# A graph-convolution stage after a state-space recurrence becomes part of the recurrence's stage

## The diff under test

The GCN stage is removed as a stage and its work is written, unrolled, into the recurrence stage. The rows x2 of chunks 4 to 6 are scaled and split where they lie after their store; those of chunks 0 to 3 are loaded back from DRAM at the start of the last chunk; those of chunk 7 are split at the end. GpSimd does the scaling and the low part, ScalarE the high part. TensorE does 4 tiles of column 0 in chunk 6 and 20 in chunk 7, between the states, and 6 of column 1 ahead of the last output; the rest follows, and it reads the adjacency bytes where they are. Three PSUM banks take the sums in turn and three the outputs. The own rows are added from the fp16 parts with an 8-bit identity. The scores are two products and a reduction on VectorE. The diff is cut to its core.

```diff
+        s1c, s12, coe, Dc = kept["s1c"], kept["s12"], kept["coe"], kept["Dc"]
+        Ds = a.sb("Ds", [P, TILES], F32)
+        ident8 = a.sb("ident8", [P, P], F8)
+        x2_back = [half_of[:, d, :].rearrange("p (b f) -> p b f", b=BLOCKS)
+                   for half_of in (dt[0], du[0]) for d in range(D)]
+        W2, bias2 = hT[0][:, 0:P], hT[0][:, P:2 * P]
+        a3 = hT[0][:, 2 * P:4 * P].rearrange("p (f c) -> p c f", c=2)
+        gax = [X[0][:, d, :] for d in range(2)]
+        gy, gres = ([X[k][:, d, :].rearrange("p (b f) -> p b f", b=BLOCKS) for d in range(2)] for k in (1, 2))
+        weighed = X[3][:, :, :].rearrange("p d (b f) -> p d b f", b=BLOCKS)
+        row = sz[0:TILES, 0, 0:P]
...
+        sums = [ps_ax[:, :], ps_B[:, :], dA[:, 0, :]]
+        outs = [dA[:, 2, :], ps_y[:, 0, :], ps_y[:, 1, :]]
...
+        EARLY = {STATE * (STEPS - 2) + n: [16 + n - 2] for n in range(2, 6)}
+        EARLY.update({STATE * (STEPS - 1) + n: tiles for n, tiles in
+                      ((0, [20, 21]), (1, [22, 23]), (7, [0, 1]), (8, [2, 3]), (9, [4, 5]), (10, [6, 7]), (11, [8, 9]),
+                       (12, [10, 11]), (13, [12, 13]), (14, [14]), (15, [15]))})
+        BACK_SCALE, BACK_HIGH, BACK_LOW = (2, 3, 5, 7), (4, 5, 7, 9), (4, 6, 9, 10)
+        FIRST_TILE = [16] + [0] * (STEPS - 1)
...
+        SPLITS = (4, 5, 0, 1, 2, 3, 6)
+        TAIL = STEPS - 1
...
+                if c - 1 in (4, 5, 6):
+                    sp.wait_ge(x2_split, split_count(c - 1))
...
+            def load_back():
+                sp.wait_ge(dA_ready, D * STATE * TAIL)
+                sp.wait_ge(B_used, STATE * TAIL)
+                sp.wait_ge(x2_stored, 16 * 4)
+                for j in range(4):
+                    sp.dma_start(x2_back[j], rows("x2", j)).then_inc(x2_loaded[j], 16)
...
+            def load_last_weights():
+                sp.wait_ge(z_done, D * TAIL)
+                sp.dma_start(W2, dram["W2"]).then_inc(w2_loaded, 16)
...
+            def load_residual(c):
+                if c >= 2:
+                    sp.wait_ge(g_res_used, c - 1)
+                sp.dma_start(gres[c % 2], rows("x2", c)).then_inc(g_res_loaded[c % 2], 16)
...
+                if c == TAIL and n == 0:
+                    load_back()
+                if c == TAIL and n == 3:
+                    load_last_weights()
             load_x(STEPS - 1)
+            sp.wait_ge(X_used, UNITS)
+            for c in range(2):
+                load_residual(c)
             store_x(STEPS - 1)
             sp.wait_ge(x2_stored, 16 * STEPS)
+            for c in range(STEPS):
+                if c + 2 < STEPS:
+                    load_residual(c + 2)
+                sp.wait_ge(x3_ready, c + 1)
+                sp.dma_start(rows("x3", c), gy[c % 2]).then_inc(x3_stored[c % 2], 16)
...
+            def scale_x2(j):
+                if j < 4:
+                    pool.wait_ge(x2_loaded[j], 16)
+                else:
+                    pool.wait_ge(x2_stored, 16 * (j + 1))
+                if j == 4:
+                    pool.wait_ge(Ds_ready, 1)
+                here = slice(BLOCKS * j, BLOCKS * (j + 1))
+                pool.tensor_tensor(x2_of(j), x2_of(j), bcast_cols(Ds[:, here], FEAT), ALU.mult).then_inc(x2_scaled, 1)
+            def split_low_part(j):
+                pool.wait_ge(x2_hi, split_count(j))
+                here = slice(BLOCKS * j, BLOCKS * (j + 1))
+                pool.tensor_tensor(Gx[:, here, 1, :], x2_of(j), Gx[:, here, 0, :], ALU.subtract).then_inc(x2_split, 1)
+            def root(c):
+                pool.wait_ge(g_var, c + 1)
+                pool.tensor_tensor(h_rstd[:, :, 1], h_rstd[:, :, 0], half[:, 0:BLOCKS], ALU.pow).then_inc(g_root, 1)
...
+                if n == 11 and c - 1 in (4, 5, 6):
+                    scale_x2(c - 1)
+                if n == 13 and c - 1 in (4, 5, 6):
+                    split_low_part(c - 1)
+                if c == TAIL and n in BACK_SCALE:
+                    scale_x2(BACK_SCALE.index(n))
+                if c == TAIL and n in BACK_LOW:
+                    split_low_part(BACK_LOW.index(n))
...
+                elif c == TAIL and q % 2 == 1:
+                    mm.then_inc(Gx_free, 1)
...
+            def neighbours(c, tiles):
+                for i in tiles:
+                    j = i // BLOCKS
+                    if j < TAIL:
+                        pe.wait_ge(x2_split, split_count(j))
+                    else:
+                        pe.wait_ge(x2_last, 1)
+                    first = i == FIRST_TILE[c]
+                    if first and c == 0:
+                        pe.wait_ge(ax_ready, STEPS)
+                    if first and c == 1:
+                        pe.wait_ge(B_used, UNITS)
+                    if first and c == 2:
+                        pe.wait_ge(scanned, D * UNITS)
+                    if first and c >= 3:
+                        pe.wait_ge(gax_ready, c - 2)
+                    for k in range(2):
+                        pe.matmul(sums[c % 3], Gx[:, i, k, :], adj_u8[:, i, nodes(c)].bitcast(F8),
+                                  start=(first and k == 0), stop=False)
+            def own(c):
+                for b in range(BLOCKS):
+                    for k in range(2):
+                        mm = pe.matmul(sums[c % 3][:, b * P:(b + 1) * P], Gx[:, BLOCKS * c + b, k, :], ident8[:, :],
+                                       start=False, stop=(b == BLOCKS - 1 and k == 1))
+                mm.then_inc(gcn_done, 1)
+            def weigh(c):
+                pe.wait_ge(gax_ready, c + 1)
+                if c == 0:
+                    pe.wait_ge(w2_loaded, 64)
+                if c >= 3:
+                    pe.wait_ge(g_taken, c - 2)
+                for b in range(BLOCKS):
+                    mm = pe.matmul(outs[c % 3][:, b * P:(b + 1) * P], gax[c % 2][:, b * P:(b + 1) * P], W2,
+                                   start=True, stop=True)
+                mm.then_inc(g_out, 1)
...
+                if m in EARLY:
+                    neighbours(0, EARLY[m])
             for m in range(UNITS - LAG, UNITS):
                 add(m)
+            neighbours(1, range(0, 6))
             output(STEPS - 1, None)
+            neighbours(0, range(24, 28))
+            neighbours(1, range(6, 28))
+            neighbours(2, range(0, 8))
+            neighbours(0, range(28, TILES))
+            own(0)
+            neighbours(1, range(28, TILES))
+            own(1)
+            neighbours(2, range(8, 16))
+            weigh(0)
+            neighbours(2, range(16, 24))
+            weigh(1)
+            neighbours(2, range(24, TILES))
+            own(2)
+            for c in range(3, STEPS):
+                neighbours(c, range(0, 8))
+                weigh(c - 1)
+                neighbours(c, range(8, TILES))
+                own(c)
+            weigh(STEPS - 1)
+            pe.wait_ge(scores_ready, STEPS)
+            pe.transpose(work[0:TILES, 0:P], s1c, ident[:, :]).then_inc(row_done, 1)
...
+            def split_high_part(j):
+                if j == 4:
+                    act.wait_ge(Gx_free, 5)
+                act.wait_ge(x2_scaled, split_count(j))
+                act.activation(Gx[:, BLOCKS * j:BLOCKS * (j + 1), 0, :], x2_of(j), ACT.Copy).then_inc(x2_hi, 1)
+            def split_tail():
+                act.drain()
+                for b in range(BLOCKS):
+                    i = BLOCKS * TAIL + b
+                    act.activation(Gx[:, i, 0, :], xt[:, b, :], ACT.Copy, scale=Ds[:, i:i + 1]).then_inc(x2_last_hi, 1)
+            def keep_sum(c):
+                act.wait_ge(gcn_done, c + 1)
+                if c >= 2:
+                    act.wait_ge(g_out, c - 1)
+                act.activation(gax[c % 2], sums[c % 3], ACT.Copy, scale=1.0 / SCALE).then_inc(gax_ready, 1)
...
+                if n == 12 and c - 1 in (4, 5, 6):
+                    split_high_part(c - 1)
+                if c == TAIL and n in BACK_HIGH:
+                    split_high_part(BACK_HIGH.index(n))
             normalize_x(STEPS - 1)
+            split_tail()
+            act.wait_ge(w2_loaded, 64)
+            act.activation(coe[:, 0, :], coe[:, 0, :], ACT.Exp, scale=-1.0).then_inc(temp_exp, 1)
+            for c in range(STEPS):
+                keep_sum(c)
+            act.wait_ge(row_done, 1)
+            act.activation(row, work[0:TILES, 0:P], ACT.Copy).then_inc(row_ready, 1)
...
-def gcn_stage(nc, kept, dram):
...
-            with sp.Fori(0, STEPS) as c:
-                for g in range(GROUPS):
-                    if g == SLOTS - 1:
-                        sp.wait_ge(ax_ready, c + 1)
-                    else:
-                        sp.wait_ge(adj_used, c * (GROUPS - 1) + (g + GROUPS - SLOTS + (g < SLOTS)))
-                    sp.dma_start(stage[:, g % SLOTS, :, :],
-                                 adj_u32[:, GROUP * g:GROUP * (g + 1), bass.ds(c * QU, QU)])\
-                        .then_inc(adj_staged[g % SLOTS], 16)
...
-            def gcn(c, g, first):
```

(169 more changed lines are left out.)

172 lines of the change are left out of this document (removed).

## The computation

```python
x = _layernorm(x + L0(x, adj, ...))        # attention
x = _layernorm(x + L1(x, adj, ...))        # gcn + recurrence over the nodes: gives x2
x = _layernorm(x + L2(x, adj, W, b))       # gives x3
x = _layernorm(x + L3(x, h0, a, temp, adj, 1))

def L2(input, adj, W, b):
    A = adj + jnp.eye(adj.shape[0], dtype=adj.dtype)
    D = 1.0 / jnp.sqrt(jnp.sum(A, axis=1))
    A = A * D[:, None] * D[None, :]
    support = input @ W
    out = A @ support
    return jax.nn.relu(out + b)

def L3(x, h0, a, temp, adj, l):
    feat_1 = x @ a[:Fdim]
    feat_2 = x @ a[Fdim:]
    e = jax.nn.leaky_relu(feat_1 + feat_2.T, ALPHA)
    ...
```

## Where the time went without the edit

| | before |
|---|---|
| time, median of 3 runs | 1585.38 us (1584.19 to 1587.15) |
| profiled execution, its own time | 1589.44 us |
| its span in the trace | 1587.9 us |
| mean granted TensorE clock | 0.946 of full |
| TensorE matmul busy | 1355.5 us (85%) |
| VectorE busy | 1129.9 us (71%) |
| ScalarE busy | 987.1 us (62%) |
| GpSimd busy | 503.2 us (32%) |

### Profiler output for the unedited kernel

One profiled execution on the slowest core, in us unless ns is written; L12 is line 12 of the kernel. 1 busy time (PEld: TensorE's weight loads), 2 busy tenths in 40 slices (PEclk: granted clock), 3 DMA queues, 4 the chain that ended last, 5 costly groups with the idle time before them and its releaser, 6 DMA issues. The chain is left out here.

```text
span 1587.9 us, 25652 instructions
## 1 busy us (share of the span) xinstructions
PE 1355.5 (85%) x8532; PEld 911.6 (57%) x8532; DVE 1129.9 (71%) x2153; ACT 987.1 (62%) x1665; POOL 503.2 (32%) x437
## 2 busy tenths in 40 slices
PE   4899999588998898999776399957999993899996
PEld 4688788233434343443322155536788883788885
DVE  5766576459989898998999422238676665777876
ACT  5787786257675766767664200017887864888873
POOL 1011000228797877879877112110000000000000
PEclk8999999789999999999999699978999996999998
DMA  9999900202222212222222355521001001112121
GB/s 123 113 116 118 110 20 27 77 28 67 72 69 60 85 54 82 68 66 75 66 81 83 107 163 165 166 75 54 20 20 40 20 26 55 47 42 57 33 60 34
DMA packets 157314, 112.87 MB, mean 71 GB/s; under 512 B 8089, under 2 KB 136129, under 8 KB 157249
## 3 DMA queue, kind: packets, MB, share of 16 engines
q1 hardware_dynamic: 122336, 89.03, 19.7%
q0 software_dynamic: 34864, 23.07, 13.9%
q10 hardware_dynamic: 48, 0.02, 0.0%
HBM read 134.87 MB, written 10.78 MB: 92 GB/s over the span
## 5 line engine op out<-in xcount | busy, mean ns | idle before, releaser
L1706 DVE TENSOR_TENSOR_SCAN mamba_X<-mamba_dA,mamba_state,mamba_X 128x512 f32<-128x512 f32 x256 | 317.0, 1272 | 22.9 <-ACT mamba_dA L1522 18.8
L1191 POOL TENSOR_TENSOR mamba_X<-mamba_X,mamba_C 128x1024 f32<-128x1024 f32 x128 | 301.6, 2356 | 23.4 <-DMA mamba_C<-scratch_dt 6.5
L1328 PE MATMUL mamba_y<-mamba_X,kept_ident 128*128 128x512 f32 x512 | 252.8, 617 | 21.3 <-DVE mamba_sz L1658 12.5
L479 PE MATMUL gat_bank<-gat_G,gat_m 128*128 128x259 f16 x2048 | 234.8, 278 | 23.1 <-DVE gat_G L752 15.4
L479 PE MATMUL mix_bank<-mix_G,mix_m 128*128 128x256 f16 x2048 | 228.0, 275 | 29.0 <-DVE mix_G L752 25.8
L479 PE MATMUL spread_bank<-spread_G,spread_m 128*128 128x260 f16 x2048 | 232.0, 276 | 19.3 <-DVE spread_G L752 15.9
L479 PEld LDWEIGHTS gat_bank<-gat_G,gat_m 128*128 128x128 fp8e4 x2048 | 201.4, 99 | 56.4 <-issue 20.6
L479 PEld LDWEIGHTS mix_bank<-mix_G,mix_m 128*128 128x128 fp8e4 x2048 | 201.3, 99 | 55.6 <-issue 27.6
L479 PEld LDWEIGHTS spread_bank<-spread_G,spread_m 128*128 128x128 fp8e4 x2048 | 199.3, 98 | 51.8 <-issue 16.1
L1522 ACT ACTIVATE mamba_dA<-mamba_dt,mamba_A 128x512 f32<-128x512 f32 x256 | 170.0, 682 | 87.2 <-DVE mamba_X L1706 86.1
L513 ACT ACTIVATE mix_m<-mix_s_now,last_s 128x512 int8<-128x512 f32 x256 | 161.2, 711 | 30.1 <-PE mix_bank L479 15.3
(11 more groups left out here) (322 smaller groups left out, 1568.5 us busy)
## 6 DMA issues: line engine op xcount, KB each, us to landing
mamba_C<-scratch_dt SPq DMA_DIRECT2D x128, 256.0 KB, 3.2
gcn_stage<-kept_adj SPq DMA_DIRECT2D x64, 256.0 KB, 2.7
kept_adj<-in_adjT POOLq DMA_DIRECT2D x7, 2048.0 KB, 43.9
spread_xt<-scratch_x SPq DMA_DIRECT2D x12, 256.0 KB, 3.8
mix_xt<-scratch_feat SPq DMA_DIRECT2D x12, 256.0 KB, 4.7
kept_adj<-in_xT SPq DMA_DIRECT2D x4, 512.0 KB, 6.4
kept_adj<-in_adjT POOLq DMA_DIRECT2D x4, 512.0 KB, 14.3
gat_xt<-in_x SPq DMA_DIRECT2D x8, 256.0 KB, 9.6
```

What stands on the lines that cost most here:

```text
L479: mm = pe.matmul(bank[2 * b + k][:, 0:part_width(k, wide)], mask, Gw[k][:, GROUP * g + t, :], start=(g == 0 and t == 0), stop=(g == GROUPS ...
L1191: pool.tensor_tensor(x, x, per_tile(C[m % CRING][:, :]), ALU.mult).then_inc(hC_ready, 1)
L1328: mm = pe.matmul(ps_y[:, d, :], ident[:, :], X[m % XRING][:, d, :], start=(n == 0), stop=(n == STATE - 1))
L1706: dve.tensor_tensor_scan(x[:, d, :], dA[:, i % ARING, :], x[:, d, :], state[:, n, d:d + 1], ALU.mult, ALU.add).then_inc(scanned, 1)
```

## Timing with the edit

Faster: a run takes 3.0% less time than it did.

The changed kernel took 1536.93 us (median of 4 runs, 1533.67 to 1541.05); the kernel before took 1584.79 us (4 runs, 1582.11 to 1587.15). The ratio is 0.970, 95% interval 0.967 to 0.973: 48 us faster.

What follows compares the result with a forecast made beforehand. VectorE bounds the recurrence's last chunk, TensorE the GCN stage. Output at 886 us plus 97.6, 15.2 and 0.7 gives 999.5; plus 12.7, the next stage begins near 1012, 51 us earlier: 1585.4 - 51 = 1534 us, range 1524 to 1547.

Steps and rivals of the forecast that it cites:

- the removed start-up: Gap between TensorE's last output matmul and the first sum; said to hold all of the idle, half-clock 890 to 900 us.
- 24 tiles fit between the states for nothing: Recurrence: 24 of the 256 tile pairs move into units that VectorE bounds.
- The sums at 0.216 us each: GCN stage on TensorE: 226 tiles left x 2 x 0.216 = 97.6 us.
- 15.2 us for the own rows and weights: GCN stage on TensorE: about 1.9 us per chunk for own rows and weights, 15.2 us in all.
- The end (last weights to next stage): Last weights to next stage's first matmul: 13.8 us before, less 4.0 us TensorE work, plus 2.9 us on VectorE: 12.7.
- the delay of the recurrence: Recurrence's output: 3 us added for ten GpSimd passes, 1 MB reloaded and six tiles ahead, from near 883 to 886.
- The feared side: TensorE's clock stays at half level through the unbroken sums: 98 us more, about 1632 us; slower given 0.03.

## Afterwards

### Why the prediction was right

The forecast was 1534 us, between 1524 and 1547; 1536.9 us was measured. It added three stretches of TensorE's time: the recurrence's last output matmuls end at 886 us, 113.5 us of sums, own rows and weights follow, and 12.7 us later the next stage begins, 51 us earlier than before. In the profiles it begins 49 us earlier.

**The main cause** is that TensorE, which bounds the graph-convolution stage, no longer waits and no longer does what others can do. Between the recurrence's last unit and the next stage's first matmul there were 191.74 us before and 135.26 us after, 56.5 us less. Four parts were undone one by one:

- the 30 tiles of sums in time that VectorE bounded, or ahead of the last output: putting them behind it cost 11.9 us;
- sums that need not wait for x2 to be normalised and stored: making them wait, on top of the first, cost 10.0 us, 8.1 us idle and 1.8 us because sums after the idle time ran at the half clock;
- scores off TensorE: computing them there again cost 10.5 us, 1.26 us for each of seven columns in the trace and most of the rest at the end;
- three PSUM banks in turn for the sums: making five columns wait for the copy of the column ahead, as one bank requires, cost 4.7 us, 0.94 us a column. The old stage shows this wait in seven columns, 6.6 us by that rate.

That is 39 us, of which the runs measured 37.

The other 17.5 us were not undone by a run and are read from traces. Before, 24.3 us passed from the start of the last output matmuls (880.80) to the first sum (905.14); in the run whose sums wait for the store it was 10.2 us. The 14.2 us between are the barrier (the reload begins at 892.21) and what SP issues after it: eight loads of x2 until 898.67, four small loads, and only at 901.18 the staging DMA that released the first sum. The first two fp16 parts had been ready at 897.05, so it was the place of the staging DMA in SP's queue that TensorE waited for last. That issuing it first would have won part of this in the old kernel is likely and not tested. The own rows take 0.45 us a column instead of about 0.9 us, 3.6 us in all. The sum is 56.8 us against 56.5 us measured. A column by itself agrees: it takes 17.77 - 15.15 = 2.62 us less, and scores, own rows and the wait for the copy are 1.26 + 0.45 + 0.94 = 2.65 us.

**Point by point.** That the removed start-up holds all of 890 to 900 us, with no TensorE work, was right: after the change the same window is 10.00 us busy at full clock. That 24 tiles fit between the states for nothing was right within 1 us: the last chunk took 57.7 us in the changed kernel and 56.9 to 57.0 us in three other runs that keep these sums, against 56.9 us in the two without them. The sums at 0.216 us each were right, and 15.2 us for the own rows and weights were too high: from the end of the last output matmuls (891.4) to the last weights' end (1000.6) 109.2 us passed, where 97.6 + 15.2 + 0.7 = 113.5 us had been forecast, since own rows and weights together take 0.45 + 0.89 = 1.34 us a column from start to start, and 1.9 us had been put in. The Trainium skill, "TensorE: Matmul & The Clock Gate", section "Wait — 56ns, not 53.3ns?", puts 512-column matmuls at full clock 215.7 ns apart. This trace agrees: (10.52 - 3.62) / 32 = 215.6 ns. The end (last weights to next stage) was forecast at 12.7 us and took 13.2 us.

**The term that was mis-sized** is the delay of the recurrence. The forecast added 3 us, for ten GpSimd passes in the last chunk, the reload of 1 MB and six tiles ahead of the output. It was 8.6 us: the output matmuls ended at 891.4 us, where they had ended at 882.9 and 886 was forecast. But the last chunk, where all ten passes and the reload lie, cost 0.8 us at most: it took 56.9 to 57.0 us in the five other runs that had the same passes there, and 56.9 before. The six tiles ahead of the output cost 1.1 us. What cost was the scaling and splitting of the rows of chunks 4 and 5, done in chunks 5 and 6: in GpSimd's queue they stand, with a 1.3 us wait for a store, ahead of du, the product that GpSimd makes for the next chunk and for which VectorE waits at each chunk's start. The forecast had put these at nothing. VectorE's wait for du there rose from 1.6 and 2.6 us to 4.8 and 5.8 us, and chunks 5 and 6 took 140.5 us instead of 133.2. With the same passes placed behind du they took 132.8 us and the kernel 1531.4 us. The 4.3 us by which the columns were overestimated and this error of 5.4 us nearly cancelled, so that the total came out within 3 us is in part luck.

**The feared side**, a clock at half level through the unbroken sums for 98 us more, did not come: the granted clock was 1.00 from 950 to 990 us, with TensorE busy all 40 us. Among the changed kernel and its variants the clock fell in this stretch of sums only in the one where TensorE had been made to idle 8.1 us.

**What stays open.** Chunks 5 and 6 differed by up to 2.8 us among five kernels that have the same GpSimd work there (137.7 to 140.5 us). No run isolated why, so the share of the 8 us that belongs to the changed kernel in every execution is known to about 3 us. The 14 us of barrier, reload and staging were read from the traces, not tested, and so was the price of the own rows.

### What to carry to other kernels

When a stage bound by one engine follows a stage bound by another, price the gain of a merge on the later stage's engine: what of its work fits into the earlier stage, what it waited for at the seam, and what it does that an idle engine can do; here these gave 12, 24 and 10.5 us, and each can be priced from the trace before. Price its cost on the earlier stage's engines. Work put onto a helper engine must be placed by what stands behind it in that engine's queue, not by its total slack: 2.2 us of passes and a 1.3 us wait ahead of a product that the critical engine needed cost about 3 us at each of two boundaries, and nothing once they stood behind it. Look for such a place first at the seams of a software-pipelined loop.

### What the runs showed of the hardware

A wait of TensorE shown as 0.78 us cost 0.94 us from start to start. After 8.1 us without matmuls 48 sums of 512 columns took 12.28 us instead of 10.52 us, with the granted clock at 0.66 on average in the window that held the idle time's end; after waits of 0.78 us it stayed full. Sums read adjacency bytes in place as fast as from a staging buffer that a DMA had just filled (0.216 us each in both), so the DMA traffic of the old stage, 162 GB/s from 950 to 1040 us, had not slowed them.
